# Node and attention stages in one program per engine, and diagonal sums by a 0/1 matrix product

## The edit

Node and attention stages become one block: each engine's attention program follows its node program at once, with semaphores where memory is used again. SyncE's loads for the attention stage are issued at tile 45 (`bring`), ScalarE's copy of the 0/1 matrix follows at tile 47, and GpSimd's constants are set at the start. The first pair of queries is scaled, split and turned (`turn_first`) while TensorE finishes the last tile. The diagonal sums, before by padded copies and reductions on VectorE, become matmuls of the coefficients with a constant matrix C_DIAG. The last waits of the node stage (s_zero, s_tst) move to GpSimd and ScalarE; s_zero counts the blank fills (48 instead of 24, each of half the size) and the store of the edge scores. Changes of indentation are left out of the diff.

```diff
+    for f in range(HD, NF):
+        d, i = divmod(f, HD)
+        for x in (i, (i + d) % HD):
+            c[f % 128, C_DIAG + f // 128 * HD + x] = 1
...
+            with nc.Block() as block:
...
+                def _(act):
+                    scalar_a(act)
+                    scalar_b(act)
...
+                def _(pe):
+                    tensor_a(pe, turn_first)
+                    tensor_b(pe)
...
 sync_a:
+                if isinstance(t, int) and t == BRING:
+                    sp.wait_ge(s_prep, 10)
+                    sp.wait_ge(s_whi, 5)
+                    bring(sp)
 scalar_a, step:
+                if isinstance(t, int) and t == BRING + 2:
+                    act.wait_ge(b_src, 16)
+                    act.activation(sel[:].rearrange("p s m -> p (s m)"), sel_raw, ACT.Copy).then_inc(b_sel, 1)
 tensor_a, last tile:
+                        if last and g == 1:
+                            turn_first(pe)
 vector_a, end of the node stage:
-                for g in range(G):
-                    dve.tensor_reduce(dsum[:, g, 0, :], view(acc_sb[:, g, HD:HD + 1], 0, [[1, HD], [HD, ND - 1]]),
-                                      AX_X, ALU.add).then_inc(s_fin, 1)
...
 gpsimd_b:
+            pool.wait_ge(s_tst[0], 16 * TILES // 2)
+            pool.wait_ge(s_tst[1], 16 * TILES // 2)
+            pool.wait_ge(s_zero, 16 * (FILLS_A + 1))
...
 scalar_b:
+            high(0, 0)
+            turned(0, 0, 0)
+            act.wait_ge(s_bp, 2)
+            for g, (done, n) in enumerate(((s_acc0, 1), (s_kv, TILES))):
+                act.wait_ge(done, n)
+                act.activation(acc_sb[:, g, :], p_acc[g][:, :], ACT.Copy, scale=temp_p[:, 1, g:g + 1]).then_inc(s_acc, 1)
+            turned_f(0, 0)
+            act.wait_ge(s_ct, 2)
+            act.activation(coef[:, 1, :, :].rearrange("p c m -> p (c m)"), p_y[1][:, :], ACT.Copy,
+                           scale=0.5).then_inc(s_acc, 1)
+            act.wait_ge(s_two_s, 1)
+            act.wait_ge(s_zero, 16 * (FILLS_A + 1))
+            act.activation(s_two[:], p_dp[:, 0:D], ACT.Copy).then_inc(s_two_d, 1)
+            run(act, 0, PAIR_N + 3, step)
 tensor_b:
+            def diagonals():
+                for g, (done, n) in enumerate(((s_fin, FIN_C0), (s_acc, 3))):
+                    pe.wait_ge(done, n)
+                    pe.matmul(p_y[g][0:HD, 0:128], xx[:, g, :, :].rearrange("p a i -> p (a i)"), ident, start=True, stop=False)
+                    for c in range(CH):
+                        mm = pe.matmul(p_y[g][0:HD, 0:128], cst[:, C_DIAG + c * HD:C_DIAG + (c + 1) * HD], coef[:, g, c, :],
+                                       start=False, stop=c == CH - 1)
+                    mm.then_inc(s_ct, 1)
...
 tensor_b, step 0: fill 0, turn_f, turn_coef, fill 1, turn_sums, diagonals, turn_hl, gram_rows, fill 2, ...
```

More of the change, by code:

```diff
@@ L161, in build @@
             ones64 = keep("ones64", [128, PT], F32R)
[L162 to L166, removed]
+            temp_p = keep("temp_p", [128, 3, G])
@@ new lines, in build @@
+            idx = keep("idx", [PT, 2, 2, 2], I32)
+            alr_g = keep("alr_g", [PT, 2, 2, GH])
+            loads = (wprojT, bproj, gate_w, gate_b, bproj_t, gate_t, gateb_t)
+            marks = (ones_b, tri_b, one_hot, before, eps2, half2)
+            sync_a, gpsimd_a, scalar_a, tensor_a, vector_a, sel_raw, acc_sb, x5, p_acc, p_sum = build_a(
+                nc, sem, ExitStack(), x_v, src, dst, wg, attn_l, attn_r, wqkvT, bqkv, temp, consts, table_v, alr_v, slots,
+                x_all, q_full, idx_all, cst, ident, rq, ones64, temp_p, sel, marks)
@@ new lines, in build, with _ @@
+            sync_b, gpsimd_b, scalar_b, tensor_b, vector_b, bring, turn_first = build_b(
+                nc, sem, ExitStack(), table, alr_table, out_v, slots, x_all, q_full, idx_all, cst, ident, coef, coef5, lin,
+                gram, sums, rq, ones64, temp_p, xx, x5, sel, sel_raw, pair_sel, loads, marks, idx, alr_g, acc_sb, p_acc,
+                p_sum, lambda sp: load_first(sp, q_full, first, w1, b1, w2, b2))
+            with nc.Block() as block:
+                @block.sync
+                def _(sp):
+                    sync_a(sp, bring)
+                    sync_b(sp)
+                @block.gpsimd
+                def _(pool):
+                    gpsimd_a(pool)
+                    gpsimd_b(pool)
+                @block.scalar
+                def _(act):
+                    scalar_a(act)
+                    scalar_b(act)
+                @block.tensor
+                def _(pe):
+                    tensor_a(pe, turn_first)
+                    tensor_b(pe)
+                @block.vector
+                def _(dve):
+                    vector_a(dve)
+                    vector_b(dve)
@@ L671, in build_b, with sync_a, step @@
-def build_b(nc, sem, scope, wprojT, bproj, gate_w, gate_b, table, alr_table, out_v, slots, x_all, q_full, pair_sel, idx_all,
-            cst, ident, coef, coef5, lin, gram, sums, rq, ones64, load_first):
+        def sync_a(sp, bring):
+            for t in (0, 1):
+                sp.dma_start(x_all[:, t, :], x_v[:, t, :]).then_inc(s_x[t], 16)
+            wqkv = wqkvT.rearrange("(k p) n -> p k n", p=128)
+            sp.dma_start(w_raw[:, :, W_XT:W_XT + D], wg.rearrange("(k p) n -> p k n", p=128)).then_inc(s_w, 16)
+            sp.dma_start(w_raw[:, :, W_K:W_K + D], wqkv[:, :, D:2 * D]).then_inc(s_wk, 16)
+            sp.wait_ge(s_x[0], 16)
+            sp.dma_start(x_all[:, 2, :], x_v[:, 2, :]).then_inc(s_x[0], 16)
+            sp.dma_start(w_raw[:, :, 0:D], wqkv[:, :, 0:D]).then_inc(s_wqv, 16)
+            sp.dma_start(w_raw[:, :, D:2 * D], wqkv[:, :, 2 * D:3 * D]).then_inc(s_wqv, 16)
+            for t in (3, 4, 5):
+                sp.wait_ge(s_x[t % 2], 16 * (t // 2))
+                sp.dma_start(x_all[:, t, :], x_v[:, t, :]).then_inc(s_x[t % 2], 16)
+            for g in range(G):
+                for r in range(R):
+                    sp.dma_start(temp_p[HD * r:HD * r + HD, 0, g:g + 1],
+                                 temp[R * g + r:R * g + r + 1].partition_broadcast(HD)).then_inc(s_temp, 16)
+            sp.wait_ge(s_init, 2)
+            def step(t, u, div):
+                if inside(t, FILLS_A):
+                    sp.dma_start(slots[bass.ds(t * BLANK, BLANK), :].rearrange("(p i) d -> p i d", i=BI_A),
+                                 blank[:]).then_inc(s_zero, 16)
+                if inside(t + 6, TILES):
+                    sp.wait_ge(s_x[u], (div(0, 2) + 3) * 16)
+                    sp.dma_start(x_all[:, t + 6, :], x_v[:, t + 6, :]).then_inc(s_x[u], 16)
+                if isinstance(t, int) and t == BRING:
+                    sp.wait_ge(s_prep, 10)
+                    sp.wait_ge(s_whi, 5)
+                    bring(sp)
+                if inside(t - 1, TILES):
+                    sp.wait_ge(s_xt, t)
+                    sp.dma_start(table_v[:, t - 1, :], t_st[:, 1 - u, :]).then_inc(s_tst[1 - u], 16)
+            run(sp, 0, TILES + 1, step)
+            sp.wait_ge(s_alr, TILES)
+            sp.dma_start(alr_v, alr[:]).then_inc(s_zero, 16)
+            sp.wait_ge(s_zero, 16 * (FILLS_A + 1))
+            sp.wait_ge(s_tst[0], 16 * TILES // 2)
+            sp.wait_ge(s_tst[1], 16 * TILES // 2)
@@ new lines, in gpsimd_a, with step @@
+        def gpsimd_a(pool):
+            pool.memset(blank[:, :, 0:TOKEN], 0.0).then_inc(s_init, 1)
+            pool.memset(blank[:, :, TOKEN:RW], NO_TOKEN).then_inc(s_init, 1)
+            pool.memset(eps_t[:], LN_EPS).then_inc(s_init, 1)
+            pool.memset(ss[:, :, 0:H, 1:2], (EPS / SCALE) ** 2).then_inc(s_init, 1)
+            pool.memset(ss[:, :, H:2 * H, 1:2], EPS ** 2).then_inc(s_init, 1)
+            pool.memset(kv[:, :, :, 0:1], 1.0).then_inc(s_init, 1)
+            for at, c0 in ((2 * D, D), (0, 0), (D, 2 * D)):
+                pool.dma_start(b_raw[:, at:at + D], bqkv[c0:c0 + D].partition_broadcast(128)).then_inc(s_bias, 16)
+            for n, a in enumerate((src, dst)):
+                pool.dma_start(idx_raw[:, n, :], a.rearrange("(t p) -> t p", p=PT)).then_inc(s_ild, 16)
+            pool.memset(eps2[:], LN_EPS).then_inc(b_ini, 1)
+            pool.memset(half2[:], -0.5).then_inc(b_ini, 1)
+            pool.memset(ones_b[:], 1.0).then_inc(b_ini, 1)
+            pool.memset(one_hot[:], 0.0).then_inc(b_ini, 1)
+            pool.memset(before[:], 0.0).then_inc(b_ini, 1)
+            pool.wait_ge(s_cst, 16)
+            pool.tensor_copy(tri_b[:], cst[0:PT, C_TRI:C_TRI + PT]).then_inc(b_ini, 1)
+            pool.wait_ge(s_temp, 16 * H)
+            pool.tensor_tensor(temp_p[:, 1, :], temp_p[:, 0, :], temp_p[:, 0, :], ALU.mult).then_inc(s_bp, 1)
+            pool.tensor_scalar(temp_p[:, 2, :], temp_p[:, 0, :], 0.5, None, ALU.mult).then_inc(s_bp, 1)
+            def step(t, u, div):
+                pool.wait_ge(s_wrap, t + 1)
+                wait(pool, s_kv, t - 1)
+                for h in range(HV, H):
```

(294 more changed lines are left out.)

1452 lines of the change are left out of this document (560 added, 892 removed).

## What the kernel has to compute

```python
xn = layernorm(x)                                     # x: (6250, 256)
xt = xn @ weight                                      # edge part: 4 heads x 64
alpha = softmax(leaky_relu(alpha_l[row] + alpha_r[col], 0.01))
gnn = sum over heads of alpha[:n] * xt[col[:n]]
q, k, v = heads(xn @ Wqkv.T + bqkv)                   # 8 heads x 32
qn, kn = normalize(q) * scale * temperature, normalize(k) * scale
kv_mod = einsum('ni,nj,ne->ije', kn, kn, [1, v] / N)
y = 0.5 * einsum('ni,nj,ije->ne', qn, qn, kv_mod) + linear term + constant term
x = x + gnn + (y[1:] / y[0]) @ Wproj.T + bproj
x = x + experts(layernorm(x))                         # top-1 of 8, capacity cut
```

## Where the time went without the edit

| | |
|---|---|
| median of 3 runs | 1172.45 us (1171.66 to 1172.46) |
| profiled execution: its time, its span | 1173.44 us, 1171.6 us |
| granted TensorE clock, mean | 0.961 |
| PE busy | 1079.7 us (92% of the span) |
| DVE, ACT, POOL busy | 853.6, 724.4, 616.7 us |

### Its profile

The page is one execution under the profiler, slowest core; times in us unless marked ns, Lnnn a source line. Parts: engine busy times, 40 slices in busy tenths (PEclk is TensorE's granted clock), DMA queues, the critical chain, the costliest instruction groups (busy, mean ns, idle before and its releaser), DMA issues. The chain is left out here.

```text
span 1171.6 us, 29496 instructions
## 1 busy us (share of the span) xinstructions
PE 1079.7 (92%) x9861; PEld 836.3 (71%) x9861; DVE 853.6 (73%) x2244; ACT 724.4 (62%) x1514; POOL 616.7 (53%) x612
## 2 busy tenths in 40 slices
PE   4999999999669999999999999349999999999992
PEld 4667677777446767766676666249989988999992
DVE  5999999999736777777777776435676767777753
ACT  4666555656367776777776776036666666766662
POOL 3888888888565666666666663300123223222323
PEclk8999999999879999999999999669999999999996
DMA  3222222221321121211112214130233223332200
GB/s 116 79 73 77 74 75 75 75 75 62 18 64 31 40 55 47 56 50 42 52 49 50 51 38 142 45 111 32 70 106 82 78 72 94 95 79 73 72 16 16
DMA packets 70323, 76.37 MB, mean 65 GB/s; under 512 B 29997, under 2 KB 59438, under 8 KB 70133
## 3 DMA queue, kind: packets, MB, share of 16 engines
q1 hardware_dynamic: 42784, 55.50, 16.0%
q0 software_dynamic: 26896, 19.11, 7.0%
q10 hardware_dynamic: 576, 0.90, 0.3%
HBM read 42.22 MB, written 35.80 MB: 67 GB/s over the span
## 5 line engine op out<-in xcount | busy, mean ns | idle before, releaser
L1405 POOL DMA_INDIRECT out<-res,token x64 | 98.7, 1542 | 307.7 <-DVE res L1578 272.8
L868 ACT ACTIVATE sq<-p_sel 128x1000 f32<-128x1000 f32 x200 | 201.8, 1011 | 69.2 <-PE p_sel L961 68.8
L334 POOL TENSOR_TENSOR feat<-qk_ext 125x544 f32<-125x544 f32 x150 | 178.9, 1223 | 10.7 <-ACT qk_ext L364 10.1
L1523 DVE TENSOR_TENSOR h_lo<-h,h_hi 128x492 fp32r<-128x492 f32 x128 | 84.9, 667 | 98.8 <-ACT h_hi L1431 98.3
L1502 PE MATMUL p_o<-w_hi,h_hi 128*123 128x256 f32 x512 | 146.2, 285 | 1.1 <-DVE h_lo L1523 1.1
L1502 PE MATMUL p_o<-w_hi,h_lo 128*123 128x256 f32 x512 | 143.8, 281 | 0.0
L1502 PE MATMUL p_o<-w_lo,h_hi 128*123 128x256 f32 x512 | 143.7, 281 | 0.0
L1427 ACT ACTIVATE h<-p_h,b_now 128x492 f32<-128x492 f32 x128 | 85.1, 665 | 76.0 <-PE p_h L1479 69.3
L534 DVE TENSOR_TENSOR feat<-p_k,qk_ext 125x2176 f32<-125x2176 f32 x50 | 121.2, 2424 | 9.3 <-issue 6.7
L975 PE MATMUL p_y<-sq,coef 128*32 128x250 f32 x1600 | 105.3, 380 | 2.7 <-ACT sq L868 2.4
L500 PE MATMUL p_acc<-feat,v 125*32 125x512 f32 x800 | 105.1, 599 | 1.6 <-POOL kv L341 1.6
(11 more groups left out here) (226 smaller groups left out, 2784.0 us busy)
## 6 DMA issues: line engine op xcount, KB each, us to landing
q_all<-in_w SPq DMA_DIRECT2D x16, 1024.0 KB, 11.6
slots<-blank SPq DMA_DIRECT2D x24, 334.4 KB
slot_rows<-slots SPq DMA_DIRECT2D x16, 501.6 KB
table<-t_st SPq DMA_DIRECT2D x50, 127.0 KB
x_all<-in_x SPq DMA_DIRECT2D x50, 125.0 KB
out<-row SPq DMA_DIRECT2D x25, 250.0 KB
out<-res,token POOLq DMA_INDIRECT x64, 5.3
q_all<-in_b SPq DMA_DIRECT2D x1, 984.0 KB
```

The lines of the kernel that those rows point to most:

```text
L334: pool.tensor_tensor(products(u, h, h + 1), held_k(u, h, h + 1), shifted_k(u, h, h + 1), ALU.mult).then_inc(s_kkp, 1)
L868: act.activation(sq[:, g, r:r + 2, 2 * h:2 * h + 2, :].rearrange("p r c n -> p r (c n)"), bank[:].rearrange("p (r n) -> p r n", r=2)[:, :, ...
L1405: pool.indirect_dma_start(out, bass.IndirectOffsetOnAxis(ap=token[:, (2 * p + b - 2) % 4, i:i + 1], axis=0), res[:, b, i, :], None, bounds ...
L1523: dve.tensor_tensor(h_lo[:, c % 4, :], h32[:, c % 4, :], h_hi[:, c % 4, :].bitcast(F32), ALU.subtract).then_inc(s_hlo, 1)
```

## A guess before measuring

The bound was the handover from node to attention stage, not an engine. The denominators' product comes 9 to 10 us earlier, gathers leave TensorE about 7.5 to 8.5: 1172.45 - 8 = 1164.5 us, range 1161 to 1168.5.

## On the chip

Change in run time: +0.46%.

The changed kernel takes 1177.21 us (median of 5 runs, 1176.67 to 1178.23) against 1172.45 us before: ratio 1.0046, 95% interval 1.0031 to 1.0061. The forecast was 1164.5 us, range 1161 to 1168.5. The profiled execution took 1176.93 us, its span is 1174.9 us.

A forecast was written before the change was run, and what follows sets the result against it.

The forecast's parts named there:

- The node stage loses under 1 us, hidden by the store: Node stage: the selection matrix copy and turning the first queries cost under 1 us, hidden by the edge scores' store.
- The strongest way to the other side: five loads and the selection copy hold up table stores, 1177: Last five tiles: stores and evictions held up 2.5 us each, edge scores' store 12 us later, 1177 us; slower: chance 0.04.
- The store is not moved, and TensorE's product must wait for it: Handover: the edge scores' store ends near 324, the denominators' product comes near 325, 9 to 10 us earlier than 334.34.
- From there the rest runs as before: Attention stage after the first exponential: TensorE has gained about 7.5 to 8.5 us and the rest is unchanged.
- The gathers cut the gain by 2 us: Handover: GpSimd's gathers wait for the store, come only about 2.5 us earlier; exponential near 337 against 344.71.
- The diagonal sums by matmul, the early loads, the early first pair: Start of the attention stage: loads, constants, first queries and the diagonal sums' shuffles all come off the path.

## Looking back

### Why the prediction was wrong

**The main cause.** The gain behind the store of the edge scores came (7.65 us), but two losses outweighed it: 5.7 us in the node stage and 6.2 us in the first step of the attention stage. Taken away alone, the first was worth 5.5 us of the kernel's time and the second 3.9. The first comes mainly from a part of the change that the forecast did not price: the blank fills are cut from 24 of 328 rows to 48 of 164 rows, both over 82 partitions. SyncE's issues then take 0.8 to 2.7 us where most took 0.24 to 0.29, table stores land late, ScalarE waits for them before it evicts a tile, and a tile takes 5.95 us in place of 5.77 from about the sixteenth on. The last tile's eviction and the store of the edge scores come 5.7 us later. The finer fills put alone into the kernel before moved the store back by 3.3 us and made it 0.27% slower (1177.1 against 1173.7 us beside it). The fills laid over 80 partitions, and nothing else, brought the changed kernel from 1177.2 to 1171.75 us, with the store issued at 306.55, not 313.00 (not run side by side: the kernel before took 1172.45 and 1173.73 us beside them). In the traces a fill of half the size runs for 4.0 us from its first packet to its last, where a whole one ran for 6.9 in two tiles, and one over 80 partitions for 1.3.

**"The node stage loses under 1 us, hidden by the store."** This is the first step that failed: the node stage lost 5.7 us. The forecast priced the selection copy and the first turns and overlooked the fills, which stand in the same change. And nothing of a delay in the node stage can be hidden by that store, because the store is issued behind the last tile: 5.7 us late at the tile is 5.7 us late at the store's end.

**"The strongest way to the other side: five loads and the selection copy hold up table stores, 1177."** The path, table stores that hold up evictions, was the right one, but its main cause is not, and that the time came out at 1177 is luck: the store was pushed back by 5.7 us, not 12, and the rest was lost behind it. In the changed kernel the loads cost something only on top of the full queue: over the last five tiles it lost 0.9 us, where the finer fills without the loads regained 1.0, so some 1.9 of the 5.7 us. With the fills spread, the tiles with the loads took 5.73 and 5.56 us, no more than before.

**"The store is not moved, and TensorE's product must wait for it."** Right, and measured: ScalarE and GpSimd are released by that store at 330.9 and 331.2, 18 us after its issue, as the engines were before (325.4 after 307.3). The product follows the store's issue by 19.39 us in place of 27.04. The gain of 7.65 us is somewhat less than the 9 to 10 forecast: waiting engines go on 18 us after the store's issue, where the forecast had 16.7, and the product comes 1.45 us behind that, not 1. Where the scores were stored tile by tile, in the changed kernel with nothing else altered, the product came 12.2 us after the last eviction in place of 20.1, so the hold is the store's.

**"From there the rest runs as before."** This failed too. From the denominators' product to the first exponential it took 16.5 us in place of 10.4. The change puts the split of the second pair of queries behind the denominators in the first step, where TensorE waits 3.0 us for it. The wait costs twice: the granted clock, back at 0.98 before it, is 0.50 again from 340 to 346, and sixteen contractions take 1.90 us there in place of 1.05. With that split moved into the idle time ahead, the exponential came 3.9 us earlier and the kernel took 1173.3 us; together with the spread fills 1166.5 us. The forecast took the order inside the step for unchanged because its operations were.

**"The gathers cut the gain by 2 us."** The forecast let the gathers hold the first exponential. Not so: the scores' maximum was taken off by 340.8, but ScalarE came to the exponential's table load only at 347.6, behind its own squares and evictions, which waited for TensorE. It was like that in the kernel before: the maximum off by 339.8, the table load at 343.4.

**The diagonal sums by matmul, the early loads, the early first pair** came off the path as forecast: TensorE was through with its turns and diagonals at 324.8 and then idle until 332.4. What they gained beyond the 7.65 us lies hidden behind the store. With the two losses taken away, the fills spread and the second pair split early, the kernel took 1166.5 us beside 1173.5 for the kernel before: 7.1 us of the 8 forecast, by edits that the change did not have. With the scores also stored tile by tile it took 1162.6 us.

### What to carry to other kernels

Price every hunk of a diff that issues transfers, also those that only re-cut them: where a queue was nearly full, the same bytes in smaller pieces can choke it, and every transfer behind them waits. Look at the length of the issues in the queue's timeline: when it grew from a quarter of a microsecond to two, the queue was full here, although the engines' mean DMA share (here 0.23 in both kernels) said nothing of it. And when a handover is shortened, follow the first step behind it to its end: what waits there next, and at which clock, decides how much of the gain is left.

### What was not expected

- 50 fills over 80 partitions load the queue far less than 48 over 82: fill issues of 0.32 us in place of 0.86 (medians), and 5.5 us of the kernel's time. The number of partitions in a DMA mattered more here than its bytes: from first packet to last a fill took 1.3 us in place of 4.0.
- One store of 97.7 KB in runs of 16 bytes holds its waiters for 18 us after its issue, at 7 GB/s. Fifty stores of 125 such runs each cost the tiles nothing that can be seen where the fills were spread, and left the node stage 35.3 us late where they lay over 82 partitions.
- With the second pair split early but the fills as they were, the granted clock fell to 0.50 in 346 to 348 after an idle time of TensorE of 1.56 us; in other runs the same idle time left it at 1.00. Why was not tried.
